# Second sequence's tail in two halves, a new instruction order in the drain, no fillers, one clear moved

### Which function is being tuned?

```python
x = x + 0.5 * ffn(layernorm(x))      # x is (16, 512, 128) float32
x = x + attention(layernorm(x))      # 16 heads of 8, softmax of q k^T / 4, then wo and bo
x = x + 0.5 * ffn(layernorm(x))

def ffn(x):                          # 128 -> 512 -> 128, ternary weights
    h = gelu(x @ ternary(W1).T + b1) # exact gelu
    return h @ ternary(W2).T + b2
```

### What does the change do?

- B's tail after the last probabilities works on two halves of 256 tokens, each with its own semaphores: `o_out_piece`, `turn_o_piece`, `scale_piece`, `turn_attn_piece`, `attn_out_piece`, `project_out_piece`, `att_residual_piece`, `statistics_piece`, `centred_piece`, `turn_piece`, `high_piece`, `low_piece`, `hidden_piece`, `gelu_piece`, `ffn_out_piece`, `ffn_residual_piece`, and the store. A's second feed-forward stage keeps its sizes.
- TensorE's drain is in another order; A's hidden and output layers are cut by hidden block and set between B's halves. The four filler matmuls are gone.
- VectorE scales group 14 after copying out A's `x_hi` instead of before.
- GpSimd's clear of `q_rows` for A (128 x 3072) stands after `inverse_std(A, att)` instead of before it.

```diff
@@ SyncE
-            for b in range(NB):
-                e.wait_ge(second[b].done, T)
-                e.dma_start(out[b].rearrange("(p j) d -> p j d", j=T), res[:, b, :, :]).then_inc(stored, 16)
-            e.wait_ge(stored, 16 * NB)
+            e.wait_ge(second[A].done, T)
+            e.dma_start(out[A].rearrange("(p j) d -> p j d", j=T), res[:, A, :, :]).then_inc(stored, 16)
+            for i in range(2):
+                e.wait_ge(last.done, i + 1)
+                e.dma_start(out[B].rearrange("(p j) d -> p j d", j=T)[:, blocks(i), :], res[:, B, blocks(i), :])\
+                    .then_inc(stored, 16)
+            e.wait_ge(stored, 16 * 3)
@@ GpSimd
-            clear_rows(A, q_rows, slice(1, NG))
             inverse_std(A, att)
+            clear_rows(A, q_rows, slice(1, NG))
...
-            inverse_std(B, second)
-            add_row(B, b2_half[:, :], second)
+            for i in range(2):
+                e.wait_ge(last.steps[i], 3)
+                e.tensor_tensor(rstd[:, B, blocks(i)], var_eps[:, B, blocks(i)], minus_half[:, blocks(i)], ALU.pow)\
+                    .then_inc(last.steps[i], 1)
+            for i in range(2):
+                e.wait_ge(last.steps[i], CENTRED + T // 2)
+                e.tensor_tensor(res[:, B, blocks(i), :], res[:, B, blocks(i), :],
+                                b2_half[:, :].unsqueeze(1).broadcast_to([P, T // 2, D]), ALU.add).then_inc(last.biased, 1)
@@ ScalarE
-            o_out(GROUPS - 1)
-            gelu(A, second)
-            high(B, second, st_bank[1])
-            gelu(B, second)
+            o_out_piece(0)
+            o_out_piece(1)
+            gelu(A, second, range(0, 1))
...
+            high_piece(0, shared)
+            high_piece(1, st_bank[0])
+            gelu_piece(0, 0)
...
+            gelu_piece(1, 3)
@@ VectorE
-            normalise(A, second, att[A].done, T)
-            scale(GROUPS - 2, s_pair[0][:, 0, :])
+            statistics(A, second, att[A].done, T)
+            centred(A, second)
             e.wait_ge(second[A].turned, T)
             e.tensor_copy(x_hi[:, A, :], s_pair[0][:, 1, :]).then_inc(second[A].hi, 1)
+            scale(GROUPS - 2, s_pair[0][:, 0, :])
             low(A, second, s_pair[0][:, 1, :])
-            scale(GROUPS - 1, st_bank[0][:, :])
-            attn_out(B, st_bank[1][:, :])
-            att_residual(B, st_bank[2][:, :])
-            normalise(B, second, att[B].done, T)
-            low(B, second, st_bank[1])
-            ffn_residual(A, second, [st_bank[0]])
-            ffn_residual(B, second, [st_bank[2]])
+            scale_piece(0, st_bank[0])
+            scale_piece(1, st_bank[1])
+            attn_out_piece(0, st_bank[2])
+            attn_out_piece(1, shared)
+            att_residual_piece(0, st_bank[0])
+            statistics_piece(0)
+            att_residual_piece(1, st_bank[1])
+            statistics_piece(1)
+            centred_piece(0)
+            centred_piece(1)
+            low_piece(0, shared)
+            low_piece(1, st_bank[0])
+            ffn_residual(A, second, [st_bank[2]])
+            ffn_residual_piece(0, st_bank[1])
+            ffn_residual_piece(1, st_bank[0])
@@ TensorE
+            def hidden_piece(i, free):
+                e.wait_ge(last.hi, i + 1)
+                e.wait_ge(last.lo, i + 1)
+                for f in range(FT):
+                    e.wait_ge(free, f + 1)
+                    w = w1_t[:, f * P:(f + 1) * P]
+                    e.matmul(h_bank(f)[:, HALF[i]], w, x_hi[:, B, HALF[i]], start=True, stop=False)
+                    e.matmul(h_bank(f)[:, HALF[i]], w, x_lo[:, B, HALF[i]], start=False, stop=True).then_inc(last.h_ps, 1)
...
-            shifted_pair(UNITS - 9)
+            weighted(GROUPS - 2, 1)
+            shifted(UNITS - 9, 0)
+            shifted(UNITS - 9, 1)
             shifted(UNITS - 8, 0)
-            weighted(GROUPS - 2, 1)
+            shifted(UNITS - 8, 1)
+            weighted(GROUPS - 2, 2)
...
+            weighted(GROUPS - 1, 0)
+            weighted(GROUPS - 1, 1)
             shifted(UNITS - 1, 0)
-            weighted(GROUPS - 1, 1)
             shifted(UNITS - 1, 1)
+            turn(A, second, in_one(s_pair[0][:, 1, :]))
             weighted(GROUPS - 1, 2)
-            turn(A, second, in_one(s_pair[0][:, 1, :]))
             weighted(GROUPS - 1, 3)
-            e.wait_ge(bank_used, len(ring))
-            turn_o(GROUPS - 1, st_bank[0])
             e.wait_ge(o_scaled_done, 1)
-            hidden_high(A, second, after_low=True)
-            turn_attn(B, st_bank[1])
-            hidden_low(A, second)
-            project_out(B, st_bank[2])
-            keep_warm(TAIL, shared[:, :])
-            ffn_out(A, second, in_one(st_bank[0]), (0,), range(FT - 1))
-            turn(B, second, in_one(st_bank[1]))
-            ffn_out(A, second, in_one(st_bank[0]), (0,), range(FT - 1, FT))
-            hidden(B, second, second[A].h_ready)
-            ffn_out(B, second, in_one(st_bank[2]), (0,))
+            e.wait_ge(second[A].lo, 1)
+            hidden_high(A, second, range(0, 1))
+            hidden_high(A, second, range(1, 2))
+            turn_o_piece(0, st_bank[0])
+            turn_o_piece(1, st_bank[1])
+            hidden_low(A, second, range(0, 1))
+            hidden_high(A, second, range(2, 3))
+            turn_attn_piece(0, st_bank[2])
+            hidden_high(A, second, range(3, 4))
+            hidden_low(A, second, range(1, 2))
+            turn_attn_piece(1, shared)
+            project_out_piece(0, st_bank[0])
+            ffn_out(A, second, in_one(st_bank[2]), (0,), range(0, 1))
+            project_out_piece(1, st_bank[1])
+            hidden_low(A, second, range(2, 3))
+            hidden_low(A, second, range(3, 4))
+            ffn_out(A, second, in_one(st_bank[2]), (0,), range(1, 2))
+            ffn_out(A, second, in_one(st_bank[2]), (0,), range(2, 3))
+            turn_piece(0, shared)
+            ffn_out(A, second, in_one(st_bank[2]), (0,), range(3, 4))
+            turn_piece(1, st_bank[0])
+            hidden_piece(0, second[A].h_ready)
+            ffn_out_piece(0, st_bank[1], range(0, 1))
+            ffn_out_piece(0, st_bank[1], range(1, 2))
+            hidden_piece(1, last.h_ready)
+            ffn_out_piece(0, st_bank[1], range(2, 3))
+            ffn_out_piece(0, st_bank[1], range(3, 4))
+            ffn_out_piece(1, st_bank[0], range(0, 1))
...
+            ffn_out_piece(1, st_bank[0], range(3, 4))
```

More of the change, by code:

```diff
@@ L26 @@
 PV_AT, O_OUT, TURN_O = (5, 7, 9, 11), 12, 13
-WARM_UP, TAIL = (14, 2), 4
+WARM_UP = 14, 2
 VW = 32
@@ L155, in __init__ @@
                 self.at_ps, self.at, self.op_ps = sem(f"{name}_at_ps"), sem(f"{name}_at"), sem(f"{name}_op_ps")
+        class Piece(Ffn):
+            def __init__(self, name):
+                super().__init__(name)
+                self.steps = [self.step, sem(f"{name}_ln_step1")]
+                self.o_out, self.o_turned, self.inv, self.scaled = (sem(f"{name}_{n}") for n in ("o_out", "o_turned", "inv", "scaled"))
+                self.at_ps, self.at, self.op_ps, self.summed = (sem(f"{name}_{n}") for n in ("at_ps", "at", "op_ps", "summed"))
         first = [Ffn(f"first{b}") for b in range(NB)]
         att = [Att(f"att{b}") for b in range(NB)]
-        second = [Ffn(f"second{b}") for b in range(NB)]
+        second = [Ffn("second0")]
+        last = Piece("last")
         k_rows_ps, q_rows_ps = sem("k_rows_ps"), sem("q_rows_ps")
@@ L210, in ring_bank, with blocks @@
             return st_bank[n % ST_BANKS] if n < drain else drain_banks[(n - drain) % len(drain_banks)]
+        def blocks(i):
+            return slice(i * T // 2, (i + 1) * T // 2)
         def rowed(tile):
@@ L342, in _ @@
             add_row(B, b2_half[:, :], first)
+            inverse_std(A, att)
             clear_rows(A, q_rows, slice(1, NG))
-            inverse_std(A, att)
             for g in range(NG, GROUPS - 1):
@@ L511, in _, with o_out_piece, high_piece, gelu_piece @@
             table_of(ACT.Gelu)
-            o_out(GROUPS - 1)
-            gelu(A, second)
-            high(B, second, st_bank[1])
-            gelu(B, second)
+            def o_out_piece(i):
+                e.wait_ge(pv_done, T * GROUPS)
+                e.wait_ge(o_turned, GROUPS - 1)
+                e.activation(o_sb[:, HALF[i]], shared[:, HALF[i]], ACT.Copy).then_inc(last.o_out, 1)
+            def high_piece(i, bank):
+                e.wait_ge(last.turned, (i + 1) * T // 2)
+                e.activation(x_hi[:, B, HALF[i]], bank[:, HALF[0]], ACT.Copy).then_inc(last.hi, 1)
+            def gelu_piece(i, f):
+                e.wait_ge(last.h_ps, FT * i + f + 1)
+                e.activation(h[:, B, f, HALF[i]], h_bank(f)[:, HALF[i]], ACT.Gelu, bias=b1_c[:, f:f + 1])\
+                    .then_inc(last.h_ready, 1)
+            o_out_piece(0)
+            o_out_piece(1)
+            gelu(A, second, range(0, 1))
+            gelu(A, second, range(1, 2))
+            gelu(A, second, range(2, 3))
```

(126 more changed lines are left out.)

### Where does the old version spend its time?

The page is one execution under the profiler, slowest core; times in us unless marked ns, Lnnn a source line. Parts: engine busy times, 40 slices in busy tenths (PEclk is TensorE's granted clock), DMA queues, the critical chain, the costliest instruction groups (busy, mean ns, idle before and its releaser), DMA issues.

```text
span 147.8 us, 2995 instructions; the slowest of 8 cores (146.8 to 147.8 us)
## 1 busy us (share of the span) xinstructions
PE 138.7 (94%) x1056; PEld 76.8 (52%) x1056; DVE 107.3 (73%) x180; ACT 106.3 (72%) x208; POOL 49.5 (34%) x83
## 2 busy tenths in 40 slices
PE   4989999999999999999999999999999999799991
PEld 4979996555543334334334344334334352278790
DVE  0973538986999998998998998998996226436501
ACT  4169447699798897897897797897897778751250
POOL 7939991895873541241011011011011003202300
PEclk9999999999999999999999999999999999999999
DMA  5930000122232122231221210000000000000011
GB/s 145 223 114 0 4 11 4 36 52 57 78 89 75 52 57 63 75 89 41 69 77 38 72 44 2 7 0 2 2 0 7 2 0 2 0 4 2 0 71 71
DMA packets 4407, 6.41 MB, mean 43 GB/s; under 512 B 1096, under 2 KB 1704, under 8 KB 4392
## 3 DMA queue, kind: packets, MB, share of 16 engines
q1 hardware_dynamic: 4392, 6.22, 16.3%
HBM read 1.78 MB, written 0.52 MB: 16 GB/s over the span
## 4 chain that ended last, share of the span: by engine, by line
PE 79%; ACT 10%; DVE 4%; issue 3%; POOL 1%; ACTq 0%; DVEq 0%; POOLq 0%
PE shared L862 22%; PE st_bank L843 17%; PE s_pair L812 9%; PE st_bank L711 6%; PE shared L740 5%; ACT probs L479 4%; PE s_pair L872 3%; PE st_bank L717 3%; ACT o_sb L494 2%; PE shared L711 2%; PE s_pair L684 2%; PE st_bank L676 1%; PE s_pair L689 1%; DVE stats L522 1%; PE st_bank L832 1%
## 5 line engine op out<-in xcount | busy, mean ns | idle before, releaser
L619 DVE TENSOR_REDUCE row_max<-s_pair 128x2 f32<-128x1024 f32 x64 | 77.0, 1224 | 7.3 <-PE s_pair L812 6.0
L479 ACT ACTIVATE probs<-st_bank 128x512 f32<-128x512 f32 x122 | 66.0, 599 | 12.3 <-PE st_bank L843 8.5
L843 PE MATMUL st_bank<-q_rows,k_rows 64*128 64x512 f32 x122 | 45.2, 453 | 0.4 <-ACT probs L479 0.3
L812 PE MATMUL s_pair<-k_rows,q_rows 64*128 64x512 f32 x128 | 43.6, 453 | 0.2 <-DVE k_rows L565 0.2
L862 PE MATMUL shared<-probs,v_aug 128*32 128x256 f32 (+1 forms) x456 | 39.4, 417 | 0.1
L843 PEld LDWEIGHTS st_bank<-q_rows,k_rows 64*128 64x128 f32 x122 | 18.6, 184 | 24.2 <-ACT probs L479 14.2
L361 POOL CAST m_stage<-row_max 128x8 fp32r<-128x8 f32 x16 | 3.0, 189 | 58.8 <-DVE row_max L619 58.8
L812 PEld LDWEIGHTS s_pair<-k_rows,q_rows 64*128 64x128 f32 x128 | 17.3, 184 | 3.1 <-issue 1.3
L862 PEld LDWEIGHTS shared<-probs,v_aug 128*32 128x32 f32 x456 | 9.0, 107 | 18.0 <-ACT probs L479 11.6
L402 ACT ACTIVATE h<-s_pair,const 128x512 f32<-128x512 f32 x16 | 9.8, 690 | 6.3 <-PE s_pair L689 4.0
L300 POOL TENSOR_TENSOR rstd<-var_eps,minus_half 128x4 f32<-128x4 f32 x6 | 6.2, 1041 | 20.4 <-DVE var_eps L532 20.3
(11 more groups left out here) (120 smaller groups left out, 150.6 us busy)
## 6 DMA issues: line engine op xcount, KB each, us to landing
q_rows<-q_parts SPq DMA_DIRECT2D x28, 64.0 KB, 2.0
k_rows<-k_parts SPq DMA_DIRECT2D x28, 64.0 KB, 2.0
const<-in_consts SPq DMA_DIRECT2D x1, 640.0 KB, 7.4
res<-in_x SPq DMA_DIRECT2D x2, 256.0 KB, 2.9
h<-in_w SPq DMA_DIRECT2D x2, 256.0 KB, 5.2
out<-res SPq DMA_DIRECT2D x2, 256.0 KB, 2.1
q_rows<-m_turned SPq DMA_DIRECT2D x16, 8.0 KB
const<-in_consts SPq DMA_DIRECT2D x1, 72.0 KB, 5.2
```

The costliest lines, as they stand in the source:

```text
L479: e.activation(probs[:, v % PROB_SLOTS, kt, s, :], ring_bank(n)[:, :], ACT.Exp, scale=SCALE)\
L619: e.tensor_reduce(row_max[:, v % 2, :, t], score_bank(n)[:, :, :], AX.X, ALU.max).then_inc(s_used, 1)
L812: i = e.matmul(score_bank(n)[:, s, :], q_rows[rows, g, hh, t * P:(t + 1) * P], k_rows[rows, g, hh, :], start=True, stop=True)
L843: e.matmul(ring_bank(n)[:, :], k_rows[rows, g, hh, kt * P:(kt + 1) * P], q_rows[rows, g, hh, :], start=True, stop=True).then_inc(bank_fill ...
```

### What were the times without the change?

| what | before |
|---|---|
| median of 3 runs | 149.64 us (149.63 to 149.78) |
| the profiled execution's own time | 149.54 us |
| its span on the slowest core | 147.8 us (146.8 to 147.8 over the cores) |
| granted TensorE clock, mean per core | 0.996 to 1.0 |
| TensorE matmuls busy | 138.7 us, 94% of the span |
| VectorE busy | 107.3 us, 73% |
| ScalarE busy | 106.3 us, 72% |
| GpSimd busy | 49.5 us, 34% |

### What did the forecast say?

TensorE, nearly dense in the tail, was taken to set the end by what it does last. Savings 0.6 + 1.0 + 0.7 + 0.3 + 0.2 less costs 0.6 and 0.5 gave 1.7 us, so 147.9 us, range 147.1 to 149.0.

### Did it help?

Change in run time: -2.9%.

| what | before | after |
|---|---|---|
| median | 149.63 us (4 runs) | 145.37 us (145.22 to 145.55, 4 runs) |
| ratio | | 0.9714 (95% interval 0.9697 to 0.9731) |
| the profiled execution's own time | 149.54 us | 145.41 us |
| its span on the slowest core | 147.8 us | 143.6 us |
| granted TensorE clock, mean per core | 0.996 to 1.0 | 0.997 to 1.0 |

The account below looks back on a forecast made before the run.

Parts of the forecast that it names:

- the reordered drain: TensorE's work at the end of attention: same TensorE work in the new order, so nothing was counted.
- Idle ahead of the last group's turn: Tail: TensorE idles 0.81 us waiting for a ScalarE copy; two of A's hidden matmuls fill about 0.6 us.
- Fillers: Tail: the four filler matmuls stand in TensorE's order and held it; dropping them saves about 1.0 us.
- Turning B's blocks without pauses: Tail: B's four turns wait for normalised blocks one by one; A's output blocks fill this, saving about 0.7 us.
- B's hidden layer in 16 matmuls of 256 columns: Tail: replaces 8 of 512 columns; at 0.16 us each, 2.6 for 2.0 us, so 0.6 us more.
- Handoffs of the halves: B's tail: each half's handoff has its own wait in a fixed order; 0.5 us taken off as an estimate.
- The closing residual: End of the tail: the 0.69 us residual becomes one of 256 columns, about 0.3 us less.
- The clear moved behind the power: Attention's first layer norm: the clear held the power; 0.2 us of the 0.6 counted as saved.
- The way to a longer time: Late VectorE and ScalarE half-steps stop TensorE; with halved matmuls this eats the 2.8 us: 150.2 us; chance of slower 0.08.

### Why the forecast had the right direction and less than half of the size

**The main cause of the miss is the drain.** The forecast was 147.9 us, 1.7 us less than before; the kernel took 145.37 us, 4.26 us less. The step that failed is that the reordered drain (the end of attention, where TensorE works off its last nine units) does the same TensorE work, for which the forecast counted nothing. With only the drain's new order in the old kernel, the time fell from 149.68 us to 148.05 us, 1.63 us of the 2.5 us between the forecast and the measured time. The list of matmuls is the same, but their cost is not a property of each one. The shifted matmuls (the scores, turned and shifted by the row maximum) use 64 rows of the array each, the two of a unit different halves, and a pair costs as much as a single one: 0.43 us against 0.42 us. A second pair right behind adds 0.23 us, where a new stretch, behind matmuls of another shape, costs 0.43 us. So each stretch costs about 0.2 us beyond its pairs. The first weights of a stretch take 0.18 us to load, and in the traces that load starts only as the matmuls of the other shape end; whether it is the whole of the 0.2 us no run separates. Under "TensorEngine Tiling (Array Packing)", section Key Properties, the Trainium skill states that changing the tiling mode drains TensorE and that tiles of one mode work in parallel; the trace agrees, with about 0.2 us for each stretch of shifted matmuls and 0.13 us for each weighted step that stands alone. Before there were nine stretches that held 3, 2, 2, 2, 1, 2, 3, 2 and 1 matmuls, which pay for eleven pairs; after there are six with 4, 4, 2, 3, 3 and 2, which pay for ten. Three stretches at about 0.2 us, one pair at about 0.2 us, and 0.33 us of waiting for the row maxima in the first stretch of the old order make the 1.16 us by which the shifted matmuls became shorter. The weighted steps (probabilities times V), more of them behind one another, gave 0.40 us, and the turns took 0.16 us more, which makes 1.40 us by the traces.

Two more runs bear on these shares. With every unit's two halves put together in the old kernel, still in nine stretches, the time fell by 0.53 us (149.05 against 149.58 us); the trace puts 0.33 us of it down to the wait for the row maxima and about 0.2 us to a pair, so the price of a pair rests on the traces more than on that time. Two more stretches in the new kernel cost 0.8 us (146.16 against 145.37 us), of which the traces put 0.5 us down to the stretches and the separated weighted steps, and the rest to new waits for ScalarE.

**The tail was forecast nearer to size, with errors that partly cancel.** The forecast took 1.7 us for everything but the drain. B's new tail, with GpSimd's moved clear and the old drain, was worth 2.1 us (ratio 0.9859 to the 149.68 us of before). With the new drain ahead of it the traces show 2.9 us from the last weighted step to the end. So 0.4 us were missed in the tail by itself and 0.5 us in what it gains from the new drain. The two largest errors in it are B's hidden layer (0.76 us) and the closing store (0.4 us). Term by term, from the traces of the old and the new kernel where no run is named:

- Idle ahead of the last group's turn: 0.6 us were expected to be filled, and 0.75 us were, but only with the new drain. With the old one TensorE waited 0.92 us for A's `x_lo` (the low part of A's turned input) in the same place. This wait is the likely reason why drain and tail together give more than the two apart (4.26 against 3.7 us); the forecast took for granted that A's matmuls would be ready.
- Fillers (four matmuls whose results nobody uses): the forecast gave them 1.0 us by themselves. Dropping them alone changed nothing (149.64 against 149.68 us), because B's normalised blocks arrived at their old time and TensorE idled 1.16 us instead of 0.23 us. They are worth something only once the halves have shortened B's chain: put back into the new kernel they cost 0.6 us (145.99 against 145.37 us), not their 1.0 us, as 0.4 us of waiting for B absorbs the rest. The forecast's sum took TensorE's work and B's chain as one path.
- Turning B's blocks without pauses: 0.7 us expected, 0.46 us measured. The second half still takes 0.62 us from its first turn to the hidden layer.
- B's hidden layer in 16 matmuls of 256 columns: 0.6 us more expected, 0.16 us less measured. The forecast put a 256-column matmul between a 128-column pass of 0.12 us and a 512-column one of 0.25 us, at 0.16 us. It costs 0.115 us (starts at 135.34, 135.46, 135.57 us), less than the 128-column pass of plain float32. "TensorE: Matmul & The Clock Gate" of the Trainium skill, section Back-to-back issue gap, gives 262 cycles for 256 columns as the gap of a single matmul, by estimate 0.109 us at 2.4 GHz. The trace, with such matmuls in a row, agrees within 0.006 us at a granted clock of 1.00. So the narrow plain float32 passes are not a point on a line by columns, and the halving was free.
- Handoffs of the halves: 0.5 us set aside, 0.27 us by the traces, if all of it is put down to them: A's hidden layer with B's turns and projection takes 3.99 us instead of 3.72 us.
- The closing residual gave its 0.3 us. The closing store of half the size, which the forecast left out, gave 0.4 us: from the last residual's end to the span's end 2.12 us instead of 2.52 us.
- The clear moved behind the power: 0.2 us expected. From A's residual to the first projection it is 5.89 us instead of 6.05 us, 0.16 us less. Nothing of it shows where the drain begins, at 113.22 us in the new kernel and 113.12 us in the old one, and the move was not tried by itself, so what it is worth stays open.
- The way to a longer time, six or more stops of some 0.4 us each, was given as 150.2 us. With the 0.6 us for B's hidden layer six stops make 3.0 us against 2.8 us, so 149.8 us; it takes seven for 150.2 us. The new tail shows one stop of that size, the 0.4 us ahead of B's hidden layer.

### What carries over to other kernels?

Where matmuls of different array shapes alternate, count stretches and pairs, not matmuls: the same list in an order with fewer changes of shape, one pair fewer and one wait less gave 1.6 us of 149.7 us. Before counting filler or slack on the busiest engine as a saving, look at which input ends the next wait: on a path that waits for another engine it is worth nothing until that engine's chain is shortened too. And when an order is mended, look at ScalarE's probabilities behind each moved step, as both runs that moved single steps of the drain (whole pairs in the old kernel, two more stretches in the new one) ran into new waits of about 0.3 us there.

### What did the runs show of the hardware that was not expected?

- Two shifted matmuls of 64 rows on different halves of the array start together (both at 117.75 us in the kernel before) and cost together what one costs, 0.43 us against 0.42 us; three cost 0.66 us, as do four, where nothing is waited for.
- A 256-column float32r matmul with its own weight load costs 0.115 us in a row of such, half of a 512-column one (0.23 us, at 16.62, 16.85, 17.09 us in the kernel before), though each load is recorded with 0.19 us.
- TensorE's granted clock stayed at 1.00 without the fillers, even with 1.16 us of idle time in one piece.
- The closing store of 128 KB landed in 1.7 us and one of 256 KB in 2.0 to 2.1 us, so the second half's store saves less than half.
